# Score and value copies of layer 0 on ScalarE, with new stage tables for all engines

### What is the reference?

```python
q_top, q_idx = jax.lax.top_k(q_logits, NQ)
queries = x[bidx, q_idx]
kv_top, kv_idx = jax.lax.top_k(kv_logits, NK)
kv_scores = jax.nn.sigmoid(kv_top)[:, :, None, :, None]
key_values = x[bidx, kv_idx]
...
v = v * kv_scores
...
attn = jax.nn.softmax(jnp.einsum('bghid,bghjd->bghij', q, k) * DH ** (-0.5), axis=-1)
o = jnp.einsum('bghij,bghjd->bghid', attn, v)
```

### What was edited?

The score copy (`se`) and the scaled value copy (`vwe`) go from VectorE to ScalarE, the banks' reader is changed to match, and the stage tables of all engines are written anew. The PE, ACT and DVE parts:

```diff
 PLAN = {
-    "ACT": ((-4, "tanh lerp"), (1, "vre lerp2 kwe ge gqe gke smalle"), (15, "axe.0 axe.1"), (45, "axe.2"),
-        (64, "axe.3"), (72, "exp"), (77, "ptne pte.0"), (80, "oe.0"), (82, "pte.1"), (88, "oe.1"), (90, "pte.2"),
-        (94, "oe.2 pte.3"), (99, "yTe"), (100, "oe.3"), (111, "xTe gates")),
+    "ACT": ((-16, "tanh"), (1, "lerp vre lerp2 kwe ge"), (15, "gqe gke smalle"), (30, "axe.0 se.0 axe.1"),
+        (42, "se.1"), (45, "axe.2 se.2"), (62, "axe.3"), (64, "se.3"), (71, "exp"), (77, "ptne pte.0"),
+        (79, "vwe.0"), (80, "oe.0"), (82, "pte.1"), (85, "vwe.1"), (87, "oe.1"), (88, "pte.2"), (92, "vwe.2"),
+        (95, "oe.2"), (96, "pte.3"), (97, "vwe.3"), (99, "yTe oe.3"), (111, "xTe gates")),
-    "PE": ((-5, "dd"), (5, "vr"), (10, "kw"), (11, "g"), (17, "gq"), (20, "gk"), (21, "small"), (24, "ax.0"),
-        (29, "s.0"), (31, "ax.1"), (44, "s.1"), (51, "ax.2"), (62, "s.2"), (63, "ax.3"), (66, "s.3"),
-        (72, "wsum.0"), (74, "wsum.1"), (77, "ptn"), (78, "pt.0"), (79, "vw.0"), (81, "o.0"), (83, "pt.1"),
+    "PE": ((-12, "dd"), (6, "vr"), (10, "kw"), (11, "g"), (17, "gq"), (20, "gk"), (21, "small"), (22, "ax.0"),
+        (32, "s.0"), (34, "ax.1"), (47, "s.1"), (52, "ax.2"), (56, "s.2"), (62, "ax.3"), (63, "s.3"),
+        (66, "wsum.0"), (72, "wsum.1"), (77, "ptn"), (78, "pt.0"), (79, "vw.0"), (81, "o.0"), (82, "pt.1"),
...
 FIRST, "PE":
-        "p.fold.6 p.fold.7 p.scan_weights gq wsum.0 p.spare.17 gk wsum.1 small ax.0 p.spare.6 s.0 ax.1 "
-        "p.spare.6 s.1 ax.2 wsum.2 s.2 ax.3 p.spare.6 s.3 wsum.3 p.spare.108 ptn pt.0 vw.0 p.spare.10 o.0 pt.1 "
-        "vw.1 p.spare.10 o.1 pt.2 vw.2 yT p.spare.6 o.2 pt.3 vw.3 att p.spare.3 o.3 p.spare.2 scat p.spare.55 "
+        "p.fold.6 p.fold.7 gq p.scan_weights gk wsum.0 small ax.0 wsum.1 s.0 ax.1 p.spare.6 s.1 ax.2 p.spare.6 "
+        "s.2 ax.3 wsum.2 s.3 p.spare.21 wsum.3 p.spare.85 ptn pt.0 vw.0 p.spare.9 o.0 pt.1 vw.1 p.spare.9 o.1 "
+        "pt.2 vw.2 yT p.spare.5 o.2 pt.3 vw.3 att p.spare.2 o.3 p.spare.2 scat p.spare.55 xT p.spare.5 gates"),
 FIRST, "DVE":
-        "p.picked ge scan.0 selq.0 selq.1 scan.1 p.scan_weights gqe smalle scan.2 se.0 se.1 scan.3 se.2 se.3 "
-        "soft.0 soft.1 shift.0 shift.1 gn1 sums.0 sums.1 gn2 root.0 vwe.0 root.1 root.2 selT vwe.1 vwe.2 vwe.3 "
+        "p.picked ge selq.0 selq.1 scan.0 scan.1 gqe p.scan_weights smalle scan.2 scan.3 soft.0 soft.1 shift.0 "
+        "shift.1 gn1 sums.0 sums.1 gn2 root.0 root.1 root.2 selT x0 join ln gates rank.1 rank.2 rank.3 rank.4 "
...
         for g in range(G):
-            r_units += [(f"ax{g}", "act"), (f"s{g}", "dve")]
+            r_units += [(f"ax{g}", "act"), (f"s{g}", "act")]
...
-            r_units += [(f"pt{g}", "act"), (f"vw{g}", "dve"), (f"o{g}", "act")]
+            r_units += [(f"pt{g}", "act"), (f"vw{g}", "act"), (f"o{g}", "act")]
...
+            def l0_se(g):
+                copy(f"s{g}", RB, sel[:, g * H * NK:(g + 1) * H * NK], RB.bank(f"s{g}")[:, :])
+
+            def l0_vwe(g):
+                n = G * (H + 1) + g
+                act.wait_ge(sig_ready, at(sig_ready) + 1)
+                copy(f"vw{g}", RB, vw[:, g % 2, :, :].rearrange("p c d -> p (c d)"), RB.bank(f"vw{g}")[:, :], smt[:, n:n + 1])
...
-            def l0_se(g):
-                dve.wait_ge(*RB.filled(f"s{g}"))
-                dve.tensor_copy(sel[:, g * H * NK:(g + 1) * H * NK], RB.bank(f"s{g}")[:, :]).then_inc(r_dve, 1)
...
-            def l0_vwe(g):
-                dve.wait_ge(*RB.filled(f"vw{g}"))
-                n = G * (H + 1) + g
-                dve.tensor_scalar(vw[:, g % 2, :, :].rearrange("p c d -> p (c d)"), RB.bank(f"vw{g}")[:, :],
-                                  smt[:, n:n + 1], None, ALU.mult).then_inc(r_dve, 1)
```

More of the change, by code:

```diff
@@ L49 @@
 PLAN = {
-    "SP": ((-127, "load"), (0, "loadx vre wsum.0 wsum.1 wsum.3 kwe")),
-    "ACT": ((-4, "tanh lerp"), (1, "vre lerp2 kwe ge gqe gke smalle"), (15, "axe.0 axe.1"), (45, "axe.2"),
[15 rows of a table removed]
+    "SP": ((-127, "load"), (0, "vre loadx wsum.0 wsum.1 kwe wsum.3")),
+    "ACT": ((-16, "tanh"), (1, "lerp vre lerp2 kwe ge"), (15, "gqe gke smalle"), (30, "axe.0 se.0 axe.1"),
[15 rows of a table added]
 }
@@ L89 @@
         "p.round.7 p.round.8 p.round.9 p.round.10 p.round.11 p.round.12 p.round.13 p.round.14 p.round.15 "
[3 rows of a table removed]
[2 rows of a table added]
+        "sig"),
 }
@@ L162, in l0_slots @@
     for g in range(G):
-        a.append([("axe", g)] + ([("se", g - 1)] if g else []))
-        a.append([("s", g)] + ([("ax", g + 1)] if g + 1 < G else []))
-    a += [[("se", G - 1)], [("soft", 0)], [("soft", 1)], [("shift", 0)], [("shift", 1)], [("exp",)], [("sums", 0)],
+        a.append([("axe", g)])
+        a.append([("s", g), ("se", g)] + ([("ax", g + 1)] if g + 1 < G else []))
+    a += [[("soft", 0)], [("soft", 1)], [("shift", 0)], [("shift", 1)], [("exp",)], [("sums", 0)],
           [("sums", 1)], [("norm",)], [], [("ptn",)], [("ptne",), ("pt", 0)], [("pte", 0), ("vw", 0)]]
@@ L976, in l1_ze @@
                 act.activation(zst[0:DH, t * P:(t + 1) * P], TB.bank(f"z{t}")[0:DH, 2 * P:3 * P], ACT.Copy).then_inc(t_act, 1)
-            st = {("l0", "tanh"): l0_tanh, ("l0", "lerp"): l0_lerp, ("l0", "lerp2"): l0_lerp2, ("l0", "vre"): l0_vre, ("l0", "kwe"): l0_kwe, ("l0", "ge"): l0_ge,
+            st = {("l0", "se"): l0_se, ("l0", "vwe"): l0_vwe, ("l0", "tanh"): l0_tanh, ("l0", "lerp"): l0_lerp, ("l0", "lerp2"): l0_lerp2, ("l0", "vre"): l0_vre, ("l0", "kwe"): l0_kwe, ("l0", "ge"): l0_ge,
                   ("l0", "gqe"): l0_gqe, ("l0", "gke"): l0_gke, ("l0", "smalle"): l0_smalle, ("l0", "axe"): l0_axe,
@@ L1789, in _ @@
                   ("l0", "selq"): l0_selq, ("l0", "gqe"): l0_gqe, ("l0", "selT"): l0_selT, ("l0", "scan"): l0_scan,
-                  ("l0", "smalle"): l0_smalle, ("l0", "se"): l0_se, ("l0", "soft"): l0_soft, ("l0", "sums"): l0_sums,
-                  ("l0", "vwe"): l0_vwe, ("l0", "gn1"): l0_gn1, ("l0", "gn2"): l0_gn2, ("l0", "root"): l0_root, ("l0", "join"): l0_join,
+                  ("l0", "smalle"): l0_smalle, ("l0", "soft"): l0_soft, ("l0", "sums"): l0_sums,
+                  ("l0", "gn1"): l0_gn1, ("l0", "gn2"): l0_gn2, ("l0", "root"): l0_root, ("l0", "join"): l0_join,
                   ("l0", "shift"): l0_shift, ("l0", "ln"): l0_ln,
```

### Where does the old version spend its time?

The page is one execution under the profiler, slowest core; times in us unless marked ns, Lnnn a source line. Parts: engine busy times, 40 slices in busy tenths (PEclk is TensorE's granted clock), DMA queues, the critical chain, the costliest instruction groups (busy, mean ns, idle before and its releaser), DMA issues.

```text
span 1538.6 us, 24271 instructions
## 1 busy us (share of the span) xinstructions
PE 1424.1 (93%) x9052; PEld 939.6 (61%) x9052; DVE 1193.0 (78%) x2068; ACT 555.7 (36%) x1230; POOL 778.4 (51%) x543
## 2 busy tenths in 40 slices
PE   4699899989999899999999899999999899998987
PEld 1587356665577456775577556774567555774465
DVE  7955787887778888787878888788878878878743
ACT  2311215631175214542165313642165312650164
POOL 1333465635755365636665365636655457543622
PEclk9699999999999999999999999999999999999999
DMA  9530202102021301202021300303021110200000
GB/s 318 186 90 1 76 1 55 43 22 62 1 56 43 82 1 28 71 8 76 1 56 43 82 1 1 97 1 82 1 56 42 51 32 1 72 19 7 0 1 8
DMA packets 35783, 72.12 MB, mean 47 GB/s; under 512 B 5858, under 2 KB 19379, under 8 KB 34003
## 3 DMA queue, kind: packets, MB, share of 16 engines
q1 hardware_dynamic: 33056, 61.93, 14.4%
q10 hardware_dynamic: 2610, 8.63, 1.5%
HBM read 59.60 MB, written 10.94 MB: 46 GB/s over the span
## 4 chain that ended last, share of the span: by engine, by line
PE 76%; DVE 15%; ACT 4%; issue 3%; POOL 1%; ACTq 1%; DMA 0%; SPq 0%; DVEq 0%; POOLq 0%
PE bank L1251 25%; PE bank L1289 8%; PE bank L1297 7%; PE bank L1312 7%; PE bank L1138 4%; DVE yg L1777 3%; PE bank L1265 3%; PE bank L1106 3%; PE bank L1083 2%; DVE vb L1512 2%; PE bank L1209 2%; PE bank L1189 2%; PE bank L1145 2%; PE bank L1200 2%; DVE nmax L1755 1%
## 5 line engine op out<-in xcount | busy, mean ns | idle before, releaser
L1251 PE MATMUL bank<-wqkv_s,x2T 128*128 128x512 f32 x960 | 454.0, 600 | 2.9 <-DVE yg L1735 2.9
L1735 DVE TENSOR_TENSOR yg<-bank,sg 128x512 f32<-128x512 f32 x336 | 225.0, 685 | 85.9 <-PE bank L1251 55.4
L1251 PEld LDWEIGHTS bank<-wqkv_s,x2T 128*128 128x128 f32 x960 | 172.2, 193 | 159.1 <-issue 142.8
L1755 DVE TENSOR_REDUCE nmax<-bank 128x1 f32<-128x512 f32 x256 | 169.4, 678 | 93.0 <-PE bank L1289 93.0
L969 ACT ACTIVATE pr<-bank,nmax 128x512 f32<-128x512 f32 x256 | 176.2, 688 | 84.1 <-DVE nmax L1755 82.5
L777 POOL TENSOR_TENSOR vv<-vv,yg 128x512 f32<-128x512 f32 x88 | 117.4, 1334 | 152.3 <-DVE yg L1735 142.9
L860 ACT ACTIVATE pt<-bank 128x512 f32<-128x512 f32 x256 | 153.1, 598 | 113.2 <-PE bank L1297 111.3
L1297 PE MATMUL bank<-ident,pr 128*128 128x128 f32 x1024 | 165.9, 285 | 5.3 <-ACT pr L969 3.7
L1297 PEld LDWEIGHTS bank<-ident,pr 128*128 128x128 f32 x1024 | 109.3, 141 | 76.0 <-issue 55.0
L1289 PE MATMUL bank<-kT,qT 64*128 64x256 f32 x1024 | 145.9, 403 | 5.5 <-ACT pr L969 3.0
L705 POOL TENSOR_TENSOR lp<-lp,aa 128x512 f32<-128x512 f32 x40 | 51.6, 1308 | 189.4 <-ACT lp L869 189.4
(11 more groups left out here) (256 smaller groups left out, 2331.9 us busy)
## 6 DMA issues: line engine op xcount, KB each, us to landing
vb<-v_scratch SPq DMA_DIRECT2D x32, 512.0 KB, 4.8
rb<-r_scratch SPq DMA_DIRECT2D x32, 512.0 KB, 6.7
rb<-pos_scratch SPq DMA_DIRECT2D x8, 1024.0 KB, 4.7
wqkv_s<-in_wqkv_dram ACTq DMA_DIRECT2D x1, 3840.0 KB, 13.9
xn<-xn_scratch SPq DMA_DIRECT2D x8, 256.0 KB, 5.3
xr<-in_x_dram SPq DMA_DIRECT2D x8, 256.0 KB, 2.9
v_scratch<-vb SPq DMA_DIRECT2D x8, 256.0 KB, 2.7
r_scratch<-rb SPq DMA_DIRECT2D x8, 256.0 KB, 2.0
```

The source lines that it names most:

```text
L1251: pe.matmul(bk[:, :], x2T[:, t * P:(t + 1) * P], wqkv_s[:, kind, e, :], start=True, stop=True)\
L1735: dve.tensor_tensor(gated(c).rearrange("p (h d) -> p h d", h=H), YB.bank(f"y{c}")[:, :].rearrange("p (h d) -> p h d", h=H), g5[:, t, 1 if ...
L1755: dve.tensor_reduce(nmax[:, a:a + 1], YB.bank(f"s{a}")[:, :], X, ALU.max, negate=True)\
```

### How fast was the old version?

| | before |
|---|---|
| median of 3 runs | 1538.88 us (1538.28 to 1540.51) |
| profiled execution | 1540.44 us, span 1538.6 us |
| TensorE matmul | 1424.1 us busy, 93% |
| VectorE | 1193.0 us, 78% |
| GpSimd | 778.4 us, 51% |
| ScalarE | 555.7 us, 36% |
| chain that ended last | TensorE 76%, VectorE 15%, ScalarE 4%, issue 3% |

### What was expected?

TensorE was taken to bound the kernel (93% of the span). From 1538.9 us, 3.8 for the first batch (3.1, 0.6 and 0.1 for the last score copy) and 3.5 for overlapped batches gave 1531.6, range 1526.0 to 1538.0.

### What happened to the run time?

About level: a run takes 0.26% more time than it did.

The changed kernel takes 1542.76 us (median of 7 runs, 1541.08 to 1545.39) against 1538.58 us for the kernel before in the same rounds: ratio 1.0026, 95% interval 1.0015 to 1.0037. It is 4.2 us slower. The profiled execution took 1543.80 us, span 1542.0 us.

A forecast was written before the change was run, and what follows sets the result against it.

The forecast's parts named there:

- The copies themselves: Seven overlapped batches: moving eight copies per batch from VectorE (78% busy) to ScalarE (36%) is worth little by itself.
- new order behind the gather: First batch's layer 0, TensorE: 4.88 us of fillers and wsum work around the key gather becomes 1.75, saving 3.1 us.
- 23 fillers fewer after the scores: First batch, TensorE: these fillers lay under the softmax, so their removal saves nothing.
- The scaled value copy: First batch, once per group on the chain: 0.75 us on VectorE, 0.60 on ScalarE; four times 0.15 saves 0.6 us.
- 0.5 us less waiting at the projections: Each overlapped batch: the first projection one chunk later hides part of TensorE's waits, 0.5 us seven times, 3.5 us.
- The strongest way to the other side: Overlapped batches: ScalarE's in-order queue adds 1.2 us waits in each of seven, costing 8.4, giving 1543.5 us; chance of slower 0.07.

### Why was the prediction wrong?

It forecast 1531.6 us, 7.3 below; measured were 1542.8, 4.2 above. The main cause of the measured outcome lies in the overlapped batches: moving the copies to ScalarE costs more there than the new tables give back. The copies alone on ScalarE, in the old tables, took 1551.5 us, 12 above. The whole change, with all tables new, took 1542.8. With the first batch's lists put back to the old order and only the overlapped tables new, the kernel took 1543.7 us, ratio 1.0027, the same as the whole change at 1.0026, so the 4 us don't lie in the new order of the first batch. The new tables without the move of the copies were not run; how much of the 4 us the tables alone would cost stays open.

Where the 4 us lie is shown in part. The period of the overlapped batches is no shorter (175.75 us for 175.85). The last boundary between layer 0 and layer 1 is 2.5 us longer, of a span that grew by 3.4: VectorE now ranks experts, with a reciprocal of 2.15 us, ahead of the addition that frees a PSUM bank, TensorE waits 2.69 us for it, and the eight matmuls behind took 1.92 us for 1.06 at the lower level of the clock. The Trainium skill, page "TensorE: Matmul & The Clock Gate", section "HAM oscillation — how this bites in real kernels", tells of waits for DMA between bursts of matmuls that throw TensorE back to the lower rate, so that the next burst starts slow. This trace agrees for a wait on another engine. But with that ranking put behind the addition again the last boundary fell from 12.2 to 10.3 us and the kernel took 1545.6 us, so this wait is not the whole of it.

The new tables also go with a lower granted clock of TensorE: median 0.976 over the changed kernel's runs, 0.982 over those of the kernel before. Over 126 undisturbed runs of ten kernels, each taken against its own kernel's mean, 0.001 less clock goes with 0.9 us more (correlation -0.73). A difference of 0.006 then comes to about 5 us, an estimate that covers the measured 4.2. It is not shown as the cause: the copies alone had a clock of 0.980 and took 1551.5 us, and filling the boundary's wait raised the clock to 0.979 and left the time. Nor is it settled which part of the tables lowers the clock: with the rank stages back (0.976), the whole boundary back but for one rank stage (0.977) or fillers in the boundary's wait (0.979) it stayed below 0.982, and none was faster.

- **The copies themselves are worth little, since TensorE doesn't wait for them; the sum had nothing for them.** This is the step that failed first. In the old tables the last score copy queued behind two exponentials on ScalarE, VectorE waited for it in order, and TensorE's wait for layer 1's exponential, ahead of its scores, rose from 1.4 us to 8.2 over six batches. The new tables bring it to 4.1, so 2.7 us of it remain.
- **The first batch saves 3.1 us by its new order behind the gather.** The work did go, but the stretch from the picked tokens to the first transposed probability fell only from 53.1 to 52.3 us. In the changed kernel's profile the clock was 0.55 from 90 to 95 us and 0.77 from 95 to 100; the projections of the weighted keys took 3.30 us for 1.73 at full clock. In three other profiles with the same first-batch lists the clock was 1.00 there, and the stretch took 49.2 to 50.3. The sum priced every matmul at the level it had before and counted fillers as pure cost; six of them stood in it with 1.28 us, which take 0.66 at full clock. Put alone into the kernel before, the new order of the gather cost 5 us (1544.7); one of the recurrence's sums waited 1.9 us for its data there, ahead of a group's scores. With the first batch's lists put back in the changed kernel the ratio is unchanged, so no gain of this step can be measured.
- **23 fillers fewer after the scores save nothing.** A misreading without weight in the sum: the 108 fillers there became 21 and 85, two fewer.
- **The scaled value copy is on the chain once per group and is 0.15 us shorter on ScalarE.** It wasn't on the chain: ten fillers of 1.24 us stood on TensorE between the values' and the output's matmuls, and the copy of 0.75 us ended under them. On ScalarE it takes 0.69 us, not 0.60, and the groups follow each other every 4.19 us before and after.
- **In each overlapped batch 0.5 us less waiting at the projections.** The wait for GpSimd's mix did fall, from 1.0 us to 0.2 per batch; the one for ScalarE's copy stayed at 1.3. But it was exchanged: a matmul of layer 0 that was moved forward to make that possible waits 1.1 us for the bank that holds layer 1's gates, and the output's bank waits up to 1.4 us behind the rank stages, while the 0.9 us that the kernel before waited for the last output's addition went. Periods in which the clock doesn't dip take 175.2 to 175.7 us before and 175.3 to 175.6 after. The prediction read what moved at the projections and not what had to move at the boundary to allow it.
- **The strongest way to the other side and the range.** New waits of 1.2 us per batch behind ScalarE's exponentials were to give 1543.5 us, within 1 us of the measured time. That nearness is luck: such waits rose by 2.7 us over six batches, less than 0.5 each. The range of 1526 to 1538 left this way out, and the removed fillers and new waits were not priced in clock.

Filling the boundary's wait with 12 unread transposes raised the median clock to 0.979 and left the ratio at 1.0028. The same page of the Trainium skill, "TensorE: Matmul & The Clock Gate", section "A second HAM failure mode: psum-queue depth-cycling", describes short idles between groups of matmuls that cycle through PSUM banks as frequent enough to make the clock swing. The higher clock after the filling fits that; no run here varies how often such idles come. Why the time didn't follow the clock stays open.

### What carries over to other kernels?

A hand-laid table is fitted to who evicts which bank: moving a copy to an idler engine is priced by the in-order queues that then wait for each other (12 us here in the old tables), not by busy shares. A copy that ends under fillers is not on the chain, and a shorter one saves nothing. When a wait shrinks in a schedule laid anew, look at the boundary of the period for the one it was exchanged for, and compare whole periods. Before fillers or slack ahead of TensorE work are counted as savings, read the granted clock behind them, and price the sum at the lower level too.

### What did the runs show of the hardware?

- ScalarE copies 128x512 fp32 out of PSUM in 0.60 us, and in 0.69 us with a scale that is a vector per partition (median of 32); VectorE takes 0.69 and 0.75 for the same.
- The same first-batch instructions had a granted clock of 0.55 from 90 to 95 us in the profile of the changed kernel and of 1.00 in those of three kernels that differ only in later batches, so a single profile doesn't tell what a table does to the clock.
- Unread transposes in TensorE's longest wait raised the median granted clock from 0.976 to 0.979 and the last batch's from 0.95 to 0.97 (profiles), without a gain in time.
